# Two small tiles padded, so that the tiles from the weights on begin at multiples of 64 bytes

## What was changed

`wscale`, which lies right ahead of `w1_hi`, takes 64 bytes per partition in place of 32; `row_rstd`, which lies ahead of all tiles of `layers`, is allocated with 48 bytes in place of 16, and its first 16 are used. Nothing else is changed; no instruction is added or left out.

```diff
             rstd0=sb("rstd0", [P, T // P]),
-            wscale=sb("wscale", [P, 8]),
+            wscale=sb("wscale", [P, 16]),
         )
         w1_hi = sb("w1_hi", [P, W1], FP32R)
...
-        core["rows"] = [sb("row_squares", [P, T // P]), sb("row_rstd", [P, 4])]
+        core["rows"] = [sb("row_squares", [P, T // P]), sb("row_rstd", [P, 12])[:, 0:4]]
```

## The program it belongs to

```
# layer 0
h = x * (scale * rsqrt(mean(x*x) + EPS)); val, gate = split(h @ up_w.T)     # 256 -> 2 x 1024
y = act_quant(val * gelu(gate)) @ weight_quant(down_w).T + x
# layer 1: attention (16 heads of 16), then a gated MLP
x = x + a_alpha * attention(ada_rmsnorm(x))                                 # W_q, W_k, W_v, W_o
x = x + f_alpha * ((silu(n @ gate_w.T) * (n @ hidden_w.T)) @ out_w.T + out_b)   # 256 -> 2 x 1024 -> 256
# layer 2: an adapter whose weights are generated per batch from the condition
# layer 3: layernorm with a conditioned shift
```

## The kernel as it stood

| what | before |
|---|---|
| time, median of 3 runs (lowest to highest) | 762.73 us (762.12 to 763.38) |
| span of the profiled execution | 761.8 us |
| TensorE matmul busy | 742.9 us, 98% |
| VectorE, ScalarE, GpSimd busy | 527.5, 357.2, 428.6 us |
| matmuls of L434 (512 columns) | 768 |
| matmuls of L1184 (512 columns) | 756, and 12 more at L1196 and L1201 |
| matmuls of L1214 (512 columns) | 384 |
| matmuls of L1034, L1069, L1152 (256 columns) | 384, 192, 192 |

### Profiler output for the unedited kernel

How to read it: one execution, slowest core, us unless ns; L and a number is a source line. 1 busy time by engine, 2 the same in 40 slices (tenths; PEclk the granted TensorE clock), 3 DMA queues, 4 the chain that set the end, 5 groups by cost and what they waited for, 6 DMA issues and landing times.

```text
span 761.8 us, 18779 instructions
## 1 busy us (share of the span) xinstructions
PE 742.9 (98%) x6756; PEld 601.7 (79%) x6756; DVE 527.5 (69%) x769; ACT 357.2 (47%) x693; POOL 428.6 (56%) x417
## 2 busy tenths in 40 slices
PE   8999999999999899999999999999999999999994
PEld 7888888888888799999987766767676767687883
DVE  3977777777789888998875654546565656443567
ACT  4444344444458688888764233323232422223454
POOL 4756556564777998999987424242423232100576
PEclk9999999999999999999999999999999999999998
DMA  8955444444432100000004668677686767578663
GB/s 247 282 105 105 105 114 102 102 103 116 117 77 51 46 3 3 2 0 0 3 3 125 180 180 236 178 235 194 185 240 180 224 203 204 156 273 314 201 223 125
DMA packets 80810, 105.57 MB, mean 139 GB/s; under 512 B 39760, under 2 KB 53296, under 8 KB 80624
## 3 DMA queue, kind: packets, MB, share of 16 engines
q1 hardware_dynamic: 79600, 103.19, 47.6%
q10 hardware_dynamic: 1152, 1.59, 0.7%
HBM read 75.09 MB, written 21.26 MB: 126 GB/s over the span
## 4 chain that ended last, share of the span: by engine, by line
PE 89%; DVE 4%; POOL 3%; issue 2%; ACT 0%; DVEq 0%; POOLq 0%; ACTq 0%
PE banks L434 23%; PE banks L1184 22%; PE banks L1214 12%; PE banks L1034 4%; PE banks L1234 4%; PE banks L451 4%; PE banks L1111 3%; PE banks L1069 3%; PE banks L1152 3%; PE banks L1093 2%; PE banks L1127 2%; PE banks L1837 2%; PE banks L1827 2%; PE banks L1816 1%; PE banks L471 1%
## 5 line engine op out<-in xcount | busy, mean ns | idle before, releaser
L1564 DVE TENSOR_TENSOR g<-banks,silu 128x512 f32<-128x512 f32 x64 | 44.2, 690 | 84.6 <-PE banks L1184 43.6
L1568 DVE TENSOR_TENSOR g_lo<-g,g_hi 128x512 fp32r<-128x512 f32 x64 | 59.1, 923 | 47.6 <-ACT g_hi L1404 47.6
L1398 ACT ACTIVATE silu<-banks 128x512 f32<-128x512 f32 x64 | 38.2, 597 | 106.8 <-PE banks L1184 106.8
L1404 ACT ACTIVATE g_hi<-g 128x512 fp32r<-128x512 f32 x64 | 40.4, 632 | 94.5 <-DVE g L1564 93.5
L434 PE MATMUL banks<-up_hi,xs_hi 128*128 128x512 f32 x256 | 81.8, 401 | 2.6 <-POOL xs_lo L363 2.6
L434 PE MATMUL banks<-up_hi,xs_lo 128*128 128x512 f32 x256 | 79.2, 391 | 0.0
L1184 PE MATMUL banks<-mlp_in_hi,w_hi 128*128 128x512 f32 x252 | 79.2, 395 | 0.0
L434 PE MATMUL banks<-up_lo,xs_hi 128*128 128x512 f32 x256 | 79.1, 390 | 0.0
L1184 PE MATMUL banks<-mlp_in_lo,w_hi 128*128 128x512 f32 x252 | 78.7, 393 | 0.0
L1184 PE MATMUL banks<-mlp_in_hi,w_lo 128*128 128x512 f32 x252 | 78.6, 393 | 0.0
L658 DVE SCALAR_TENSOR_TENSOR h<-banks,rstd,gelu 128x512 f32<-128x512 f32 x64 | 47.9, 748 | 35.8 <-ACT gelu L551 35.7
(11 more groups left out here) (213 smaller groups left out, 1830.0 us busy)
## 6 DMA issues: line engine op xcount, KB each, us to landing
gen_hyper<-in_gen_t SPq DMA_DIRECT2D x32, 512.0 KB, 4.7
gen_made<-base_w SPq DMA_DIRECT2D x64, 256.0 KB, 4.0
adapter_w<-gen_made SPq DMA_DIRECT2D x64, 256.0 KB, 3.2
tokens<-in_x_tok SPq DMA_DIRECT2D x32, 128.0 KB, 2.3
w_stage<-in_w_t SPq DMA_DIRECT2D x32, 128.0 KB, 2.4
tokens_again<-in_x_tok SPq DMA_DIRECT2D x32, 128.0 KB, 2.3
weight_slot<-adapter_w SPq DMA_DIRECT2D x4, 1024.0 KB, 8.9
x_sb<-in_x_t SPq DMA_DIRECT2D x7, 512.0 KB, 6.2
```

Of the source, the lines that this page charges most:

```text
L1398: nc.scalar.activation(silu[:, f % 2, :], bank[2 * (f % 2)][:, :], ACT.Silu).then_inc(S["silu_done"], 1)
L1404: nc.scalar.activation(gs[0][:, f % 2, :], g[:, f % 2, :], ACT.Copy).then_inc(S["g_hi_done"], 1)
L1564: nc.vector.tensor_tensor(g[:, f % 2, :], bank[2 * (f % 2) + 1][:, :], silu[:, f % 2, :], ALU.mult).then_inc(S["g_done"], 1)
L1568: nc.vector.tensor_tensor(gs[1][:, f % 2, :], g[:, f % 2, :], gs[0][:, f % 2, :].bitcast(FP32), ALU.subtract).then_inc(S["g_ready"], 1)
```

## On the chip

New time over old: 0.9964, so close to no change.

| what | before | after |
|---|---|---|
| time, median | 763.31 us (5 runs) | 760.50 us (5 runs) |
| ratio of the runs | 1 | 0.9964, 95% interval 0.9952 to 0.9975 |
| span of the profiled execution | 761.8 us | 758.7 us |
| last matmul of L434, from the first matmul | 222.1 us | 222.1 us |
| first matmul of the MLP (L1196) | 386.5 us | 386.6 us |

The kernel is faster by 2.8 us, between 1.9 and 3.7. The lower three rows say where: layer 0 and attention end at the same time as before, and all that the profiled executions differ by arises in the 316 us of the MLP.

What follows compares the result with a forecast made beforehand. The prediction took TensorE to bound the kernel. 3.8 us from L1184's odd tiles and L1214 plus 0.7 us from attention made 4.5 us off, a little less if L1214 gains only in part: 758.4 us, range 756.0 to 761.8.

Steps and rivals of the forecast that it cites:

- That TensorE sets the end, and a nanosecond per matmul there counts in full: Whole kernel: TensorE is 89% of the chain that ends last, so matmul cost reaches the end almost in full.
- That the cost goes by whether both operands begin at the same place within 64 bytes: Large matmuls: weights and input both aligned or both off cost about 228 ns, mixed 233.3; afterwards all are aligned.
- That a distance between buffers, if it were the cause, would be left as it was by the padding: no change: Weaker rival: buffers' distance or place sets the two levels, padding leaves it, no change; within 0.2% was given 0.15.
- That the odd tiles of L1184 gain 1.9 us: MLP, L1184: 384 matmuls of odd tiles each get 5 ns cheaper, 1.9 us.
- That L1214 gains the same 5 ns, 1.9 us: MLP, L1214: 384 matmuls each get 5 ns cheaper, 1.9 us; a little less if it gains only in part.
- That attention gives 0.7 us more: Attention at 256 columns: half of L1034 and all of L1152, 3 ns a matmul, 1.1 us at most, 0.7 counted.
- The strongest way to the other side: MLP rival: the streamed input's own offset made even tiles fast; aligning costs 1.9 us, 764.6 us; no separate chance given.

## Review

### Why the prediction was right, and where its reason was not

Forecast were 758.4 us, 4.5 us less than before, in a range of 756.0 to 761.8; measured were 760.50 us, 2.8 less. The direction and the range held, the mechanism did not. That they held was luck.

**What the gain is.** It comes from `row_rstd` alone: its room grew from 32 to 64 bytes, so the tiles behind it lie 32 bytes further from the layer 1 weights. The gated MLP works in 8 tiles of rows, and the inputs of its odd tiles are among the tiles behind `row_rstd` (those of the even tiles lie close behind the weights). The matmuls of gate and hidden (L1184) on them start 228.9 in place of 233.3 ns apart. With `row_rstd` padded alone, and every tile from the weights on 32 bytes off a multiple of 64, the kernel took 0.9966 of the time before; with `wscale` padded alone 0.9995. Where that distance was kept and everything moved by 64 bytes it stayed at 0.9963. Where everything was at multiples of 64 and the distance was 64 bytes more, it was 0.9998. Where the even tiles' inputs alone moved by 32 bytes, L1184 rose from 229.2 to 232.4 ns in even tiles and stayed at 228.9 in odd ones. The distance between the held weights and the streamed tile decides; that tiles begin at multiples of 64 bytes is no part of it.

**That TensorE sets the end, and a nanosecond per matmul there counts in full.** Right. The MLP was shortened by 2.1 us (315.3 to 313.2, waits of 1.1 us before the change taken out), and what follows it was only moved forward. The interval of the measured gain, 1.9 to 3.7 us, holds these 2.1.

**That the cost goes by whether both operands begin at the same place within 64 bytes.** Wrong, and the step that failed. The trace before had three combinations: both aligned (layer 0) 228 ns, both off (even tiles) 228.3, mixed (odd tiles, and L1214, the MLP's last product) 233.3. They fitted a rule of agreement. But they held two distances only: in the first two the held and the streamed tile are a multiple of 512 bytes apart, in the mixed one 32 bytes more than such a multiple. So the rule could not be told from "this distance is bad". Moving the even tiles' inputs alone by 32 bytes turned the pattern over, 232.4 ns in even tiles, which still fitted. Only a distance that agreed within 64 bytes and was another one (78,976 bytes from the weights to the first tile behind `row_rstd`) broke it: 233.1 ns in odd tiles. For the forecast itself it made no difference, as the change happened to bring 78,912, the one good distance of the four that were tried there.

**That a distance between buffers, if it were the cause, would be left as it was by the padding: no change.** Wrong too, and it is where the true cause was put aside. The room of `row_rstd` lies between the weights and the odd tiles' inputs, so the padding changes that distance by 32 bytes, from 78,880 to 78,912; only the even tiles' inputs keep theirs.

**That the odd tiles of L1184 gain 1.9 us.** Nearly right. The forecast took 5 ns for each of the 384 matmuls. Measured were 4.4 ns, 1.6 us over all of them with the waits taken out; the even tiles gave 0.1 more. (The even tiles cost 229.6 ns in the mean before; the 228.3 was one of their quickest pieces.)

**That L1214 gains the same 5 ns, 1.9 us.** Half of that by the mean, 232.9 to 230.5 ns, and less in the end. Only in the last tile, an odd one without the matmuls that generate the adapter's weights (L1234), did it fall nearly the whole way, 233.3 to 229.1. In the other odd tiles it came to 229.8 to 230.1, in the even ones to 230.9 to 231.4. There the first two to four matmuls after one of L1234, or after an even tile's L1184, mostly take 231 to 237 ns, and only then does the quick pattern begin. Besides, in four of its groups the second matmul came 0.11 us late in the trace after the change, and in none before. So over all its matmuls L1214 gave 0.4 us. The row that the forecast was taken from, 1.40 us for six, was of the last tile. With 1.6 and 0.1 us at L1184 this makes the 2.1 us of the MLP.

**That attention gives 0.7 us more.** Wrong: nothing. Its slow pieces, 2.87 us for 24, were the even tiles, whose inputs keep their distance from the weights, and they stayed at 2.87; the quick odd ones went from 2.80 to 2.83. I had put the 2.87 down to the odd tiles without counting the tiles back. At attention's three kinds of large matmul (L1034, L1069 and L1152) the mean costs changed by +0.2, -1.3 and +0.7 ns on 384, 192 and 192 matmuls, which is nothing.

**The strongest way to the other side** was that aligning would make the even tiles slow, at 764.6 us. They did not get slower (229.6 to 229.2 ns), as their inputs kept their distance from the weights; at L1184 no placement made them slow but the one that moved their inputs against the weights.

What connects the two operands in the chip stays open. No run shows why 78,912 bytes are better than 32 bytes more or less; the runs show that it is so for these tiles at these lines. Nor does one show the distances beyond, as no more than four were tried for the odd tiles and two for the even ones.

The Trainium skill, in "SBUF — State Buffer", section "Operand start alignment", asks only that an operand begin at a multiple of its element size, and says that this is about legality and not speed. All placements here are multiples of 32 bytes and so within that rule, and those that differ only by a common shift cost the same (762.81 and 762.84 us at one distance, 760.50, 760.79 and 760.85 at another). In "Specifications (TRN2)" the same page names lines of 16 bytes in SBUF; a shift by 32 bytes leaves the place within such a line as it is, which agrees with 760.79 us for the kernel with all of these tiles 32 bytes off, beside 760.50 us. But a shift of one tile against the other leaves it as it is too, and that costs up to 4.4 ns a matmul, so such lines don't explain the levels.

### What to carry to other kernels

When the trace shows two levels for the same matmul, find out which pairs of tiles have which, and move one buffer by 32 bytes at a time, each time with a run that keeps the distance and moves both. A rule read from such levels (alignment, agreement) is a guess until a run has a case that obeys the rule at another distance; here nine placements gave a spread of 0.5% in the medians, and a few bytes in any tile ahead can give or take it. In a kernel whose span is nine tenths TensorE, keep this for last, and don't expect it to survive the next change of the layout.

### What the runs showed of the hardware

A matmul's cost depends on the distance in SBUF between the weights being held and the operand being streamed. Matmuls of 512 fp32 columns at a granted clock of 0.997 of 2.4 GHz started 226.7 ns apart at best (the even tiles' settled pattern, 227, 226, 227), 228.8 in the pattern 229, 231, 226, and 233.3 at the worse distances. At 256 columns the order turns: the distance that costs L1184 3.2 ns more made the same tiles' L1034 faster, 2.81 in place of 2.87 us for 24, and of the distances of the odd tiles the one before the change, slow at 512 columns, was the quickest there (2.80 us; 2.83 after the change, 2.84 and 2.88 with the room of `row_rstd` at 128 and 96 bytes). The Trainium skill, in "SBUF — State Buffer", section "A bandwidth-pool intuition that's wrong (but worth ruling out)", gives TensorE a second, independent read port for loading weights. By that the place of the weights should not matter to the streaming; here the levels follow the distance between the two (228.9 ns at one, 233.3 at 32 bytes less), and the measurement decides, though which part of the chip ties the two together is not shown.

The cost also depends on what came before. With weights and even inputs at the addresses of the full change, even tiles of L1184 cost 229.2 ns; with only the tiles of `layers`, which L1214 streams in between, 64 bytes further on, 228.1.

In the MLP TensorE sometimes waits 0.2 to 0.46 us, behind the first L1184 group of a tile and before L1234. The trace before the change has this three times (1.1 us together), the one after never. The other kernels have it zero to two times, without any relation to the time: never with `wscale` alone and with `row_rstd` at 96 bytes, both slow, once with `row_rstd` alone, which is fast. So of the 3.1 us between the two profiled spans 1.1 is no effect of the matmuls' cost.

The cause is on two other engines. In the trace before, of all engines' rows:

```profile
546.55 2.40 POOL L713 TENSOR_TENSOR mlp_in<-x_sb,stat 128x1024 f32 x1 [9.62 <-DMA stat<-rstd_row]
...
546.65 2.86 DVE L1568 TENSOR_TENSOR g_lo<-g,g_hi 128x512 fp32r<-128x512 f32 x1 [0.70 <-ACT g_hi L1404]
...
549.43 1.27 DVE L1615 TENSOR_TENSOR gen_made<-gen_made,banks 128x512 f32<-128x512 f32 x2
...
550.85 1.09 PE L1234 MATMUL banks<-gen_hyper,gen_factors 64*64 64x512 f32 x8 [0.32 <-DVE gen_made L1615]
```

VectorE's L1568 began just behind GpSimd's L713 and took 2.86 us in place of its usual 0.69; L1615 came that much later, and L1234 waited for it. In the trace after, the same L1568 began 0.5 us ahead of L713 and took 0.69. In the nine traces together 67 of the 576 L1568 took over 0.9 us, and every one of them began while GpSimd's L713, L717 or L720 ran. All ten of TensorE's waits of this kind follow, by some 4 us, one that took 2.7 us or more and began at most 0.24 us behind L713. Which of the two begins first is a matter of tenths of a microsecond; one trace of each kernel can't show whether the placement has a hand in it.

By its mean, L1568 looked like a second effect of the change. Before, after, and then with `wscale` alone:

```profile
L1568 DVE TENSOR_TENSOR g_lo<-g,g_hi 128x512 fp32r<-128x512 f32 x64 | 59.1, 923 | 47.6 <-ACT g_hi L1404 47.6
```

```profile
L1568 DVE TENSOR_TENSOR g_lo<-g,g_hi 128x512 fp32r<-128x512 f32 x64 | 55.1, 860 | 47.6 <-ACT g_hi L1404 47.6
```

```profile
L1568 DVE TENSOR_TENSOR g_lo<-g,g_hi 128x512 fp32r<-128x512 f32 x64 | 54.1, 845 | 47.6 <-ACT g_hi L1404 47.6
```

With `wscale` alone it is quickest of the three, and the kernel is as slow as before: its mean is no sign of the gain. It touches TensorE through the waits above, and the four groups of L1214 that came late after the change also follow, by 3.6 us, an L1568 of 2.2 us.
